# Expert weights gathered as W1 of two slices and then W2 of the same two, with second products six units behind the first

## What was changed

The weights lie in DRAM as W1 of two slices, then W2 of the same two, and a gather brings one such half: 2 MB as before, 8 per expert. W1 of a pair is gathered after the first product of its odd slice, W2 after the second product of its odd slice. A second product runs six units after its first one, and `hs` has eight tiles. At the start, pair 0 is loaded during attention, pairs 1 and 2 after its last projection, pair 3 after it.

```diff
+LD = 6
+RH = LD + 2
+NQ = NSL // 2
-    s_wld = [sem(f"s_wld{i}") for i in range(NSL)]
+    s_wld = [[sem(f"s_wld{i}_{j}") for j in range(2)] for i in range(NQ)]
-    hs = sb(stk_D, "hs", [128, 3, 4, TB], BF16)
+    hs = sb(stk_D, "hs", [128, RH, 4, TB], BF16)
-    Wsl = sb(stk_E, "Wsl", [128, NSL, 16 * FS], BF16)
+    Wsl = sb(stk_E, "Wsl", [128, NQ, 2, 16 * FS], BF16)
+    def w1(s, c0, n):
+        o = 8 * FS * (s % 2) + c0
+        return Wsl[:, NQ - 1 - s // 2, 0, o:o + n]
+    def w2(s, c0, n):
+        o = 8 * FS * (s % 2) + c0
+        return Wsl[:, NQ - 1 - s // 2, 1, o:o + n]
...
         def up(n):
             b, k = UNITS[n]
-            t.wait_ge(s_wld[k], 16 * (b + 2))
+            t.wait_ge(s_wld[k // 2][0], 16 * (b + 2))
...
         def down(n):
             b, k = UNITS[n]
+            t.wait_ge(s_wld[k // 2][1], 16 * (b + 2))
             t.wait_ge(s_gel, n + 1)
...
             up(n)
-            if n >= 1:
-                down(n - 1)
-        down(NUN - 1)
+            if n >= LD:
+                down(n - LD)
+        for n in range(NUN - LD, NUN):
+            down(n)
...
-        def weights(b, s):
-            g.indirect_dma_start(out=Wsl[:, wsl(s), :], out_offset=None, in_=wed[:, :],
-                                 in_offset=bass.IndirectOffsetOnAxis(ap=widx[:, b, s:s + 1], axis=0),
-                                 bounds_check=last_w, oob_is_err=False).then_inc(s_wld[s], 16)
+        def weights(b, q, i):
+            g.indirect_dma_start(out=Wsl[:, NQ - 1 - q, i, :], out_offset=None, in_=wed[:, :],
+                                 in_offset=bass.IndirectOffsetOnAxis(ap=widx[:, b, 2 * q + i:2 * q + i + 1], axis=0),
+                                 bounds_check=last_w, oob_is_err=False).then_inc(s_wld[q][i], 16)
...
-        for n in range(NUN):
-            b, k = UNITS[n]
+        for n in range(NUN + LD):
+            b, k = UNITS[n] if n < NUN else (NB, 0)
...
-            if b + 1 < NB:
-                g.wait_ge(s_dn, n + 1)
-                weights(b + 1, k)
+            if k % 2 and b + 1 < NB:
+                g.wait_ge(s_u, n + 1)
+                weights(b + 1, k // 2, 0)
+            if n >= LD:
+                b, k = UNITS[n - LD]
+                if k % 2 and b + 1 < NB:
+                    g.wait_ge(s_dn, n - LD + 1)
+                    weights(b + 1, k // 2, 1)
```

More of the change, by code:

```diff
@@ L99, in build_nc @@
     b2d = nc.dram_tensor("b2", [NEXP, D], F32, kind="ExternalInput").ap()
-    wed = nc.dram_tensor("we", [NEXP * NSL * 128, 16 * FS], F32, kind="ExternalInput").ap()
+    wed = nc.dram_tensor("we", [NEXP * NQ * 2 * 128, 16 * FS], F32, kind="ExternalInput").ap()
     cstd = nc.dram_tensor("cst", [128, 256], F32, kind="ExternalInput").ap()
@@ L217, in build_nc @@
     xT = sb(stk_D, "xT", [128, RXT, 8, TB], BF16)
-    hs = sb(stk_D, "hs", [128, 3, 4, TB], BF16)
+    hs = sb(stk_D, "hs", [128, RH, 4, TB], BF16)
     yo = sb(stk_D, "yo", [128, 2, D], F32)
-    sb(stk_D, "pad", [128, 1952], F32)
+    sb(stk_D, "pad", [128, 672], F32)
     stk_E = ExitStack()
-    Wsl = sb(stk_E, "Wsl", [128, NSL, 16 * FS], BF16)
-    def wsl(s):
-        return NSL - 1 - s
+    Wsl = sb(stk_E, "Wsl", [128, NQ, 2, 16 * FS], BF16)
[5 more added lines that the diff above has]
+        return Wsl[:, NQ - 1 - s // 2, 1, o:o + n]
     stk_E.close()
@@ L385, in up @@
                 for dc in range(8):
-                    mm = t.matmul(ps_h[TURN_U[n] % 2][:, c, :], Wsl[:, wsl(k), FS * dc + 128 * c:FS * dc + 128 * (c + 1)],
+                    mm = t.matmul(ps_h[TURN_U[n] % 2][:, c, :], w1(k, FS * dc + 128 * c, 128),
                                   xT[:, b % RXT, dc, :], start=(dc == 0 and c == 0), stop=(dc == 7 and c == 3))
@@ L396, in down @@
                 for c in range(4):
-                    mm = t.matmul(ps_y[:, b % 3, 512 * dh:512 * (dh + 1)], hs[:, n % 3, c, :],
-                                  Wsl[:, wsl(k), 8 * FS + D * c + 512 * dh:8 * FS + D * c + 512 * (dh + 1)],
+                    mm = t.matmul(ps_y[:, b % 3, 512 * dh:512 * (dh + 1)], hs[:, n % RH, c, :],
+                                  w2(k, D * c + 512 * dh, 512),
                                   start=(k == 0 and c == 0), stop=(k == NSL - 1 and c == 3))
@@ L690, in dve @@
                 flipped(FLIP_AT[n])
-            if n >= 1 and UNITS[n - 1][1] == NSL - 1:
-                yrows(UNITS[n - 1][0])
-        yrows(NB - 1)
+            if n >= LD and UNITS[n - LD][1] == NSL - 1:
+                yrows(UNITS[n - LD][0])
+        for n in range(NUN - LD, NUN):
+            if UNITS[n][1] == NSL - 1:
+                yrows(UNITS[n][0])
         def fin(i):
@@ L783, in act @@
             s.wait_ge(s_u, n + 1)
-            if n >= 3:
-                s.wait_ge(s_dn, n - 2)
+            if n >= RH:
+                s.wait_ge(s_dn, n - RH + 1)
             for c in range(4):
-                a = s.activation(out=hs[:, n % 3, c, :], in_=ps_h[TURN_U[n] % 2][:, c, :], func=AF.Gelu,
+                a = s.activation(out=hs[:, n % RH, c, :], in_=ps_h[TURN_U[n] % 2][:, c, :], func=AF.Gelu,
                                  bias=b1g[:, b % RB1, 4 * k + c:4 * k + c + 1])
@@ L852, in w_part, with first @@
                         in_=wqkv[:, w0:w0 + 512].rearrange("(c p) f -> p c f", p=128)).then_inc(s_w[kind][half], 16)
+        def first(q):
+            for i in range(2):
+                g.dma_start(out=Wsl[:, NQ - 1 - q, i, :],
+                            in_=wed[128 * (2 * q + i):128 * (2 * q + i + 1), :]).then_inc(s_wld[q][i], 16)
         x_chunk(0)
@@ L873, in pool @@
             x_chunk(c)
[L874 to L878, removed]
+            if c == 6:
+                first(0)
+        last_x, last_w = g.to_reg(NEXP * TPC - 1), g.to_reg(NEXP * NQ * 2 * 128 - 1)
         last_b, last_y = g.to_reg(NEXP * 128 - 1), g.to_reg(NB * TB - 1)
         g.wait_ge(s_grp, LAST_QKV + 1)
-        for s in range(3, 6):
-            g.dma_start(out=Wsl[:, wsl(s), :], in_=wed[128 * s:128 * (s + 1), :]).then_inc(s_wld[s], 16)
+        for q in range(1, 3):
+            first(q)
         g.wait_ge(s_av, NPAIR)
@@ L886, in pool @@
         g.wait_ge(s_gd, len(EV_DVE))
-        for s in range(6, NSL):
-            g.dma_start(out=Wsl[:, wsl(s), :], in_=wed[128 * s:128 * (s + 1), :]).then_inc(s_wld[s], 16)
+        first(3)
         g.wait_ge(s_slot, 2)
@@ L918, in pool @@
         tokens(1)
-        for s in range(NSL):
-            g.wait_ge(s_wld[s], 16)
-            weights(0, s)
-        for n in range(NUN):
-            b, k = UNITS[n]
+        for q in range(NQ):
+            for i in range(2):
+                g.wait_ge(s_wld[q][i], 16)
+                weights(0, q, i)
+        for n in range(NUN + LD):
+            b, k = UNITS[n] if n < NUN else (NB, 0)
             if k == 0 and b + 2 < NB:
@@ L964, in make_in_maps @@
     w2 = np.asarray(L0_ffn_W2, dtype=np.float32).reshape(NEXP, NSL, FS // 128, 128, D)
[L965 to L968, removed]
+    w1 = w1.transpose(0, 3, 2, 1, 4).reshape(NEXP, NQ, 2, 128, 8 * FS)
+    w2 = w2.transpose(0, 1, 3, 2, 4).reshape(NEXP, NQ, 2, 128, 8 * FS)
+    we = np.empty((NEXP, NQ, 2, 128, 2, 8 * FS), np.float32)
+    we[:, :, 0] = w1.transpose(0, 1, 3, 2, 4)
+    we[:, :, 1] = w2.transpose(0, 1, 3, 2, 4)
+    we = we.reshape(NEXP * NQ * 2 * 128, 16 * FS)
     b1 = np.ascontiguousarray(np.asarray(L0_ffn_b1, dtype=np.float32).reshape(NEXP, DFF // 128, 128)
```

## The program it belongs to

```python
x = L0_attn_x                                           # (2, 8192, 1024)
x = _layernorm(x + _L0_attn_ref(x, L0_attn_w_qkv))      # 16 heads, windows of 128, three windows of context
# _L0_ffn_ref: 8 experts, the best 2 per token
gate_probs = jax.nn.softmax(x @ Wg + bg, axis=-1)
topk_probs, topk_idx = jax.lax.top_k(gate_probs, 2)     # then normed to sum 1 -> weights per expert
h = jax.nn.gelu(jnp.einsum('bsd,edf->bsef', x, W1) + b1, approximate=False)   # W1 (8, 1024, 4096)
y = jnp.einsum('bsef,efd->bsed', h, W2) + b2                                  # W2 (8, 4096, 1024)
x = _layernorm(x + jnp.einsum('bsed,bse->bsd', y, weights))
```

## The kernel as it stood

| | |
|---|---|
| time, median of 3 (lowest to highest) | 1877.09 us (1861.14 to 1881.05) |
| profiled execution | 1871.93 us, span of its slowest core 1870.3 us |
| spans of cores 0 to 3, of cores 4 to 7 | 1857.6 to 1870.3 us, 1801.8 to 1829.7 us |
| TensorE busy | 1581.8 us, 85% |
| first products, busy | 631.4 us |
| second products, busy | 597.8 us |
| weights on the chain that ended last | 23% |
| DMA of the queue that gathers, share of 16 engines' span | 54.1% |

### Profiler output for the unedited kernel

How to read it: one execution, slowest core, us unless ns; L and a number is a source line. 1 busy time by engine, 2 the same in 40 slices (tenths; PEclk the granted TensorE clock), 3 DMA queues, 4 the chain that set the end, 5 groups by cost and what they waited for, 6 DMA issues and landing times.

```text
span 1870.3 us, 44052 instructions; the slowest of 8 cores (1801.8 to 1870.3 us)
## 1 busy us (share of the span) xinstructions
PE 1581.8 (85%) x17514; PEld 1118.4 (60%) x17514; DVE 415.9 (22%) x861; ACT 643.8 (34%) x2028; POOL 473.1 (25%) x496
## 2 busy tenths in 40 slices
PE   3899999996059988998997998899898899899932
PEld 3466666663047765776675776676676676677600
DVE  0366667766300000000000000000000000000055
ACT  1355655563013322332232232232232232233246
POOL 2000000000643332332333232233233232232141
PEclk9899999996569999999999999999999999999955
DMA  9599763108910399189599279639959869600086
GB/s 157 69 202 272 241 203 89 31 25 138 250 42 19 75 177 174 43 151 178 115 191 180 56 131 176 136 69 180 181 100 183 158 140 172 131 25 25 35 292 247
DMA packets 83049, 255.29 MB, mean 136 GB/s; under 512 B 43498, under 2 KB 50522, under 8 KB 70562
## 3 DMA queue, kind: packets, MB, share of 16 engines
q0 software_dynamic: 67872, 181.55, 54.1%
q1 hardware_dynamic: 14978, 70.92, 10.8%
HBM read 1400.62 MB, written 70.78 MB: 787 GB/s over the span
## 4 chain that ended last, share of the span: by engine, by line
PE 56%; DMA 27%; issue 6%; DVE 5%; ACT 3%; POOL 2%; DVEq 1%; ACTq 0%; POOLq 0%; SPq 0%
DMA Wsl<-we,widx 23%; PE ps_h L386 22%; PE ps_y L397 20%; PE ps_qk L267 6%; PE ps_sc L297 3%; PE ps_pt L339 2%; DMA wqkv_b<-wqkv 2%; POOL xs L894 2%; DVE stats L436 1%; DMA out<-outb 1%; DVE probsT L442 1%; PE ps_qk L273 1%; ACT probs_u L760 1%; PE ps_av L314 1%; PE ps_h L375 1%
## 5 line engine op out<-in xcount | busy, mean ns | idle before, releaser
L386 PE MATMUL ps_h<-xT,Wsl 128*128 128x128 bf16 x9984 | 631.4, 223 | 95.9 <-DMA Wsl<-we,widx 84.6
L386 PEld LDWEIGHTS ps_h<-xT,Wsl 128*128 128x128 bf16 x9984 | 600.1, 100 | 170.9 <-issue 115.9
L787 ACT ACTIVATE hs<-ps_h,b1g 128x128 bf16<-128x128 f32 x1248 | 356.9, 368 | 870.8 <-PE ps_h L386 865.5
L397 PE MATMUL ps_y<-Wsl,hs 128*128 128x512 bf16 x2496 | 597.8, 383 | 0.0
L900 POOL DMA_INDIRECT Wsl<-we,widx x312 | 308.8, 990 | 836.5 <-PE ps_y L397 793.3
L397 PEld LDWEIGHTS ps_y<-Wsl,hs 128*128 128x128 bf16 x2496 | 234.2, 99 | 227.1 <-issue 10.8
L684 DVE COPY xT<-ps_h 128x1024 bf16<-128x1024 bf16 x39 | 27.0, 691 | 906.9 <-PE ps_h L375 859.5
L436 DVE TENSOR_REDUCE stats<-ps_sc 128x1 f32<-128x384 f32 x256 | 141.1, 555 | 182.1 <-PE ps_sc L301 77.7
L267 PE MATMUL ps_qk<-xT_S,wqkv_b 128*128 128x128 bf16 x2176 | 137.2, 224 | 28.4 <-DMA mask_b<-maskr 27.7
L760 ACT ACTIVATE probs_u<-ps_sc,stats 128x384 bf16<-128x384 f32 x256 | 147.4, 583 | 28.6 <-DVE stats L436 23.2
L267 PEld LDWEIGHTS ps_qk<-xT_S,wqkv_b 128*128 128x128 bf16 x2176 | 127.8, 100 | 28.7 <-issue 28.7
(11 more groups left out here) (139 smaller groups left out, 674.7 us busy)
## 6 DMA issues: line engine op xcount, KB each, us to landing
xs<-x1r SPq DMA_DIRECT2D x32, 1024.0 KB, 15.2
ys<-yo SPq DMA_DIRECT2D x39, 512.0 KB
Wsl<-we POOLq DMA_DIRECT2D x8, 2048.0 KB
xch<-xh SPq DMA_DIRECT2D x16, 512.0 KB, 4.2
out<-outb SPq DMA_DIRECT2D x16, 512.0 KB, 7.1
wqkv_b<-wqkv POOLq DMA_DIRECT2D x6, 1024.0 KB, 30.5
Wsl<-we,widx POOLq DMA_INDIRECT x312
xT_S<-xt POOLq DMA_DIRECT2D x18, 256.0 KB, 11.0
```

Of the source, the lines that this page charges most:

```text
L386: mm = t.matmul(ps_h[TURN_U[n] % 2][:, c, :], Wsl[:, wsl(k), FS * dc + 128 * c:FS * dc + 128 * (c + 1)], xT[:, b % RXT, dc, :], start=(dc ...
L397: mm = t.matmul(ps_y[:, b % 3, 512 * dh:512 * (dh + 1)], hs[:, n % 3, c, :], Wsl[:, wsl(k), 8 * FS + D * c + 512 * dh:8 * FS + D * c + 512 ...
L787: a = s.activation(out=hs[:, n % 3, c, :], in_=ps_h[TURN_U[n] % 2][:, c, :], func=AF.Gelu, bias=b1g[:, b % RB1, 4 * k + c:4 * k + c + 1])
```

## Timing with the edit

The edit cost 9.6% of the run time.

The change made the kernel slower: the runs compared gave 2043.4 and 2062.4 us, against 1861.14 to 1881.05 us before, a ratio of 1.096 with a 95% interval of 1.077 to 1.115.

What follows compares the result with a forecast made beforehand. TensorE was taken to set the expert stage's pace, about 3.57 us per unit, with waits for weights at changes of expert. Waits of 27 us per change against 12, seven times, add about 100 us: 1970 us, range 1905 to 2030.

Steps and rivals of the forecast that it cites:

- Slower by a collision of two gathers and an idle queue: Expert stage: W1 of pair q+1 and W2 of pair q issued in one unit; slower by over 1% given 0.84.
- a wait of about 8 us, three times per change of expert: Second products: the later gather, needed 17.8 us after the first is issued, lands at about 26 us.
- the lateness can't be made up: Gather queue: the next pair can't be issued before the wait of about 8 us ends, so the queue rests.
- 27 us per change against 12: Expert stage: waiting per change of expert after against before, seven times, about 100 us more.
- The 12 us of before: Kernel before: TensorE's waits for weights, 84.6 us in all over seven changes, about 12 us each.
- 26 us in all: Two gathers of a pair: 23 to 26 us of transfer in a row, about 26 with issue and landing.
- The slower products: TensorE after a long wait: products take 3.57 us instead of 1.79, another 1 to 2 us.
- The rival: Gather queue: idle gaps give 260 GB/s, 8 us; waits about 20 us, time 1820 us; faster by over 1% given 0.10.
- The second products never waited for the activation, so the longer lag saves nothing: TensorE's second products: no waits for the activation before, so no gain from the longer lag.

## Looking back

### Why the prediction was right in its mechanism and too low in its size

The main cause of the slowdown: with a lag of six units the gather of W1 for the next pair of slices and that of W2 for the present pair are issued in the same unit. The second of them is needed five units (17.8 us) after the first is issued, but used 27.8 us after it in the pair looked at. TensorE waits, 22 times for 180.3 us on one core and 203.2 us in all for weights against 64.5 us before; and as the next pair can be issued only after the wait, the queue rests about 10 us each time. With the lag set to three and nothing else changed but the number of activation tiles, the two gathers fell about three units apart, the queue had no rests, the waits were 105.6 us and the kernel took 1909 to 1911 us instead of 2043 to 2062.

- Slower by a collision of two gathers and an idle queue: right. The forecast said a wait of about 8 us, three times per change of expert; measured were three in each of seven changes, 8.5 us on average. That the lateness can't be made up is what the rests in the queue show.
- The size, about 100 us more (1970 us, at most 2030): too low; the spans of the slowest core after and of the same core before differ by 179 us. The step that failed is the sum "27 us per change against 12". On that core, waits were 203.2 / 7 = 29 us per change and the products made slower after them (203 us of waits leave TensorE busy 28.8 us longer than before) another 4 us; before, the waits were 64.5 / 7 = 9 us. So it was 33 against 9, about 24 us per change instead of 15, or 167 us instead of 105.
- These 63 us have four parts. The first products' waits, 22.9 us in all on that core, were put at nothing. The 12 us of before are right for the core they were read on, the one with the most waiting (84.6 us), but the others had 42.9 to 75.4 us, while all cores of the changed kernel wait 203 to 216 us; on the core that became the slowest that is 20 us too much for before. The long waits were 25.8 us per change and not 24 (12 us in all): a pair took the 24 us of transfer that were forecast, but 3.8 us around it for issue and landing, where the forecast had 26 us in all. The slower products were 4.1 us per change; the forecast, at the low end of its own terms (three times 8 plus 1 to 2 us), left 3 us for them (8 us in all).
- Not in the sum at all: the start. Two weight loads instead of three lie in the attention stage, so six instead of five come between the last projection and the scatters in GpSimd's queue. The expert stage began 15 us later on that core, 8.5 us on the mean of the cores. With one of the loads put back early it began at 522.7 us instead of 534.3 on that core, 10 us earlier on the mean, and the mean span fell by 9 us.
- The rival, that a gather alone would run at 260 GB/s and the pair would nearly fit: it didn't happen. A pair took 24 us, as the forecast's 23 to 26 us had it, and the half that opens a change, with only a store of results beside it in the DMA engines, took about 12.5 us for its 2.1 MB, or 168 GB/s. The Trainium skill, "HBM Reference", section "Specifications (TRN2)", gives about 358 GB/s of memory bandwidth per core when both cores of a pair stream; the rows come near it, since the gathers read float32 and write bfloat16, so that the 4.2 MB written in 24 us are 175 GB/s, and 350 GB/s read. That this bandwidth is the limit was not tried.
- "The second products never waited for the activation, so the longer lag saves nothing": right. With no weights moved in the expert stage (all blocks with expert 0's), the changed kernel took 1797.4 us and the kernel before 1769.1, one run of each, so the lag brought no gain; 14 us of these 28 are the later start. It follows that about 246 us of the changed kernel (2043.4 - 1797.4) and about 92 us of the one before (1861 - 1769.1) hang on the movement of weights.

What stays open: with the lag at three the kernel still took 2.6% more than before, with 106 us of waits against 64.5 on that core, and with a lag of one 4.6% more, though the queue rested in neither. The order of the units leaves 27 units from the issue of a change's first gather to the use of its last one before, 26 with the lag of three and 24 with one. With the measured waits added, all three come to 105 to 107 us per change, about what a full queue takes for eight gathers. That fits, but was worked out and not tried. Of the 28 us without moved weights, the 14 us that are not the later start are explained on some cores only.

### What to carry to other kernels

Write down, for each transfer, the moment its buffer comes free and the moment its data is needed, in steps of the loop; two transfers that come free in one step need twice the time within the shorter slack, however the averages look. Where the engine waits for the second before it can free the buffer of the next, the queue rests, and then the cost is the wait and not the small difference between transfer rate and use. Count also the steps from the first issue of a burst to its last use: they have to cover the time of all its transfers, with the queue full. Choose a lag so that frees are spread evenly: three units here, where pairs recur every six, took half of the waiting away at no cost in bytes.

### What the runs showed of the hardware

A long wait costs more than its length. In the changed kernel's windows around one (core 3: window, us, busy times, granted clock, DMA share, GB/s) the granted clock is 1.00 before it, falls while TensorE is idle and is still low after it:

```profile
1020.00:1059.00 39.00, 37.83 (x423) 26.91 (x420) 3.83 (x4) 12.21 (x44) 12.89 (x13) 1.00 0.69 138
1059.00:1070.60 11.60, 1.95 (x32) 1.80 (x32) 0.00 (x0) 1.14 (x4) 0.99 (x1) 0.80 0.91 200
1070.60:1074.00 3.40, 3.16 (x8) 1.20 (x9) 0.00 (x0) 0.00 (x0) 0.00 (x0) 0.50 0.00 0
1074.00:1077.00 3.00, 3.00 (x34) 2.80 (x33) 0.00 (x0) 0.00 (x0) 0.00 (x0) 0.64 0.00 0
```

At 0.50, the 1.2 GHz level, the second product after the wait took 3.36 us (1070.84 to 1074.20) instead of 1.73, and the first product behind it 2.73 instead of 1.79: 2.6 us on top of 9.25 us of idling.

The last 2 MB gather of a pair was used about 1.8 us after its last bytes (1069 to 1070.84), and the first bytes moved about 2 us after the first issue (1043.02 to 1045). The Trainium skill, "DMA: Bandwidth & Descriptors", section "Anatomy of one DMA — SWDGE (gpsimd) path", puts the fixed cost of a transfer on GpSimd's path at about 2.0 us, most of it behind the last byte. The 1.8 us agree with that share; with the 2 us ahead of the first byte, half of them GpSimd's own instruction, it was about 3.8 us in all for this pair.
